# Second expert FFN: slots that carry the residual row, and results scattered straight into the output

## The diff under test

In the second FFN the slots hold 257 values in place of 129: the normalized row, the token's number, and the row of X. For that X and XNI become one tile, whose row is scattered whole; the first FFN scatters its first 129 values. The filling of the slots is written row by row, now for the residual part as well, and its count of transfers goes from six to nine. SyncE loads the residual rows of each group into a tile XGX, behind all loads of the normalized rows. VectorE instead of ScalarE takes the second FFN's results from PSUM, and adds XGX to them on the way (`rows_out`). GpSimd scatters the sums to the output itself, with a bounds check that drops the spare rows. The load of BACK, the addition over X and the stores of the output go away in the second FFN; the first is as before.

```diff
--- before.py
+++ after.py
@@ -209,8 +210,8 @@
         pow16 = sb("pow16", [P, EXPERTS])
         slot_base = sb("slot_base", [P, EXPERTS])
 
-        X = sb("X", [P, TILES, D])
-        XNI = sb("XNI", [P, TILES, ROW])
+        XNI = sb("XNI", [P, TILES, ROW + D])
+        X = XNI[:, :, ROW:ROW + D]
         XN = XNI[:, :, 0:D]
         XNT = sb("XNT", [P, TOKENS])
...
@@ -246,6 +247,7 @@
         TOKEN = arena[:, 0:GTILES * ROW].bitcast(I32).rearrange("p (j d) -> p j d", d=ROW)
         XGT = [arena[:, 4776 + 512 * i:4776 + 512 * (i + 1)] for i in range(2)]
         H = [arena[:, 5800 + 2048 * i:5800 + 2048 * (i + 1)].rearrange("p (f n) -> p f n", f=FC) for i in range(2)]
+        XGX = arena[:, 9920:9920 + GTILES * D].rearrange("p (j d) -> p j d", d=D)
         KR = arena[:, 0:2048]
         ABOVE = [arena[:, 2048 + 1024 * i:2048 + 1024 * (i + 1)].bitcast(BF16) for i in range(3)]
...
@@ -306,7 +308,7 @@
         pos = sb("pos", [P, TILES], I32)
         used = sb("used", [P, 2], I32)
 
-        XS = [dram(f"XS{f}", [SLOTS, ROW]) for f in range(2)]
+        XS = [dram("XS0", [SLOTS, ROW]), dram("XS1", [SLOTS, ROW + D])]
         BACK = dram("BACK", [TOKENS + SLOTS, D])
...
@@ -531,10 +533,17 @@
             sp.wait_ge(arena_zeroed, 1)
             for f in range(2):
                 a, b = FILL_A * P, (FILL_A + FILL_B) * P
-                sp.dma_start(XS[f][0:a, :].rearrange("(p j) d -> p (j d)", p=P), fill_a).then_inc(slots_zeroed, 16)
-                sp.dma_start(XS[f][a:b, :].rearrange("(p j) d -> p (j d)", p=P), fill_b[:, 0:FILL_B * ROW]
-                             ).then_inc(slots_zeroed, 16)
-                sp.dma_start(XS[f][b:SLOTS, :], fill_b[0:SLOTS - b, FILL_B * ROW:]).then_inc(slots_zeroed, 16)
+                sp.dma_start(XS[f][0:a, 0:ROW].rearrange("(p j) d -> p j d", p=P),
+                             fill_a.rearrange("p (j d) -> p j d", d=ROW)).then_inc(slots_zeroed, 16)
+                sp.dma_start(XS[f][a:b, 0:ROW].rearrange("(p j) d -> p j d", p=P),
+                             fill_b[:, 0:FILL_B * ROW].rearrange("p (j d) -> p j d", d=ROW)).then_inc(slots_zeroed, 16)
+                sp.dma_start(XS[f][b:SLOTS, 0:ROW], fill_b[0:SLOTS - b, FILL_B * ROW:]).then_inc(slots_zeroed, 16)
+            sp.dma_start(XS[1][0:a, ROW:ROW + D].rearrange("(p j) d -> p j d", p=P),
+                         fill_a.rearrange("p (j d) -> p j d", d=ROW)[:, :, 0:D]).then_inc(slots_zeroed, 16)
+            sp.dma_start(XS[1][a:b, ROW:ROW + D].rearrange("(p j) d -> p j d", p=P),
+                         fill_b[:, 0:FILL_B * ROW].rearrange("p (j d) -> p j d", d=ROW)[:, :, 0:D]).then_inc(slots_zeroed, 16)
+            sp.dma_start(XS[1][b:SLOTS, ROW:ROW + D], fill_b[0:SLOTS - b, FILL_B * ROW:FILL_B * ROW + D]
+                         ).then_inc(slots_zeroed, 16)
 
             def ffn_io(f):
...
@@ -542,11 +551,26 @@
                 for g in LOADS:
                     e, s0, rows = EGROUPS[g]
                     j, full = ETILE[g], sum(r == P for r in rows)
-                    sp.dma_start(XGI[:, j:j + full, :], XS[f][s0:s0 + full * P, :].rearrange("(j p) d -> p j d", p=P)
+                    sp.dma_start(XGI[:, j:j + full, :], XS[f][s0:s0 + full * P, 0:ROW].rearrange("(j p) d -> p j d", p=P)
                                  ).then_inc(group_loaded[g], 16)
                     if rows[-1] < P:
-                        sp.dma_start(XGI[0:rows[-1], j + full, :], XS[f][s0 + full * P:s0 + full * P + rows[-1], :]
+                        sp.dma_start(XGI[0:rows[-1], j + full, :], XS[f][s0 + full * P:s0 + full * P + rows[-1], 0:ROW]
                                      ).then_inc(group_loaded[g], 16)
+
+                if f == 1:
+                    for g in LOADS:
+                        e, s0, rows = EGROUPS[g]
+                        j, full = ETILE[g], sum(r == P for r in rows)
+                        sp.dma_start(XGX[:, j:j + full, :],
+                                     XS[f][s0:s0 + full * P, ROW:ROW + D].rearrange("(j p) d -> p j d", p=P)
+                                     ).then_inc(residual_loaded[g], 16)
+                        if rows[-1] < P:
+                            sp.dma_start(XGX[0:rows[-1], j + full, :],
+                                         XS[f][s0 + full * P:s0 + full * P + rows[-1], ROW:ROW + D]
+                                         ).then_inc(residual_loaded[g], 16)
+
+                    sp.wait_ge(returned, RETURNS * (f + 1))
+                    return
 
                 sp.wait_ge(returned, RETURNS * (f + 1))
                 back = BACK[0:TOKENS, :].rearrange("(t p) d -> p t d", p=P)
@@ -613,11 +637,6 @@
             sp.wait_ge(pv_step, KB_BASE[NU] * HPI)
             sp.dma_start(W2s[:, :, :, :], W2.rearrange("e (c p) d -> p e c d", p=P)).then_inc(experts_loaded, 16)
             ffn_io(1)
-            ot = out.rearrange("b (t p) d -> p (b t) d", p=P)
-            for g in range(GROUPS):
-                sp.wait_ge(res_ready, g + 1)
-                sp.dma_start(ot[:, 4 * g:4 * g + 4, :], X[:, 4 * g:4 * g + 4, :]).then_inc(out_stored, 16)
-            sp.wait_ge(out_stored, 16 * GROUPS)
...
@@ -681,7 +700,7 @@
             def move_tokens(f):
 
                 if f == 0:
-                    pool.wait_ge(slots_zeroed, 96)
+                    pool.wait_ge(slots_zeroed, 144)
                     step(pool.memset(VALL[:, :, :, :, HD:VW], 1.0))
                     settle()
                     pool.sem_inc(consts_set, 1)
@@ -689,15 +708,21 @@
                     if t == RANKED[RANK_OF[t]][0]:
                         pool.wait_ge(pos_ready, len(RANKED) * f + RANK_OF[t] + 1)
                     pool.indirect_dma_start(out=XS[f][:, :], out_offset=bass.IndirectOffsetOnAxis(ap=pos[:, t:t + 1], axis=0),
-                                            in_=XNI[:, t, :], in_offset=None).then_inc(scattered, 16)
+                                            in_=XNI[:, t, 0:(ROW, ROW + D)[f]], in_offset=None).then_inc(scattered, 16)
 
                 for g, (e, s0, rows) in enumerate(EGROUPS):
                     pool.wait_ge(group_loaded[g], 16 * (1 + (rows[-1] < P)) * (f + 1))
                     pool.wait_ge(y_ready, len(EGROUPS) * f + g + 1)
                     for j, r in enumerate(rows, ETILE[g]):
-                        pool.indirect_dma_start(out=BACK[:, :],
-                                                out_offset=bass.IndirectOffsetOnAxis(ap=TOKEN[0:r, j, D:ROW], axis=0),
-                                                in_=XG[0:r, j, :], in_offset=None).then_inc(returned, 16)
+                        at = bass.IndirectOffsetOnAxis(ap=TOKEN[0:r, j, D:ROW], axis=0)
+                        if f == 0:
+                            pool.indirect_dma_start(out=BACK[:, :], out_offset=at,
+                                                    in_=XG[0:r, j, :], in_offset=None).then_inc(returned, 16)
+                        else:
+
+                            pool.indirect_dma_start(out=out.rearrange("b t d -> (b t) d"), out_offset=at,
+                                                    in_=XG[0:r, j, :], in_offset=None,
+                                                    bounds_check=TOKENS - 1, oob_is_err=False).then_inc(returned, 16)
 
             move_tokens(0)
...
@@ -948,7 +973,7 @@
                 act.wait_ge(logit_ready, f + 1)
                 act.activation(ex[:, :, :], r8a[:, :, :], ACT.Exp).then_inc(exp_ready, 1)
                 if f == 0:
-                    act.wait_ge(slots_zeroed, 96)
+                    act.wait_ge(slots_zeroed, 144)
                 for g in range(GROUPS):
                     k = bk.read(act, ("keyrow", f, g))
...
@@ -969,8 +994,7 @@
                     act.copy(XG[:, j:j + full, :], y[:, 0:full, :]).then_inc(h_ready, 1)
                     if rows[-1] < P:
                         act.copy(XG[0:rows[-1], j + full, :], y[0:rows[-1], full, :]).then_inc(h_ready, 1)
-                    h_count[0] += 1 + (rows[-1] < P)
-                    act.wait_ge(h_ready, h_count[0])
+                    act.wait_ge(h_ready, H_COUNT[g])
                     act.sem_inc(act_freed, 1)
                     act.sem_inc(y_ready, 1)
 
@@ -984,7 +1008,7 @@
                             act.wait_ge(ps_ready, bk.index[("yT", f, g - 2)] + 1)
                         act.activation(H[g % 2][:, c, 0:n], PS[:, k, 0:n], ACT.Relu,
                                        bias=b1T[:, FC * e + c:FC * e + c + 1]).then_inc(act_freed, 1)
-                    if g not in (0, TAIL):
+                    if f == 0 and g not in (0, TAIL):
                         rows_back(g - 1)
                     k = bk.read(act, ("yT", f, g))
...
@@ -1697,32 +1723,53 @@
                         dve.tensor_scalar(H[g % 2][:, c, 0:n], PS[:, k, 0:n], b1T[:, FC * e + c:FC * e + c + 1], 0.0,
                                           ALU.add, ALU.max).then_inc(dve_freed, 1)
 
+                def rows_out(g):
+                    e, s0, rows = EGROUPS[g]
```

(66 more changed lines are left out.)

## The program it belongs to

```python
x = x + attn_a(layernorm(x))
x = x + ffn(layernorm(x))
x = x + attn_b(layernorm(x))
x = x + ffn(layernorm(x))
return x

def ffn(x):
    tokens = x.reshape(T, D)                      # T = 2048, D = 128
    final_e = route(tokens, router_w)             # one of 8 experts; at most 320 tokens in each but expert 0
    for e in range(E):
        h = relu(tokens @ W1[e] + b1[e])          # 512 wide
        y = h @ W2[e] + b2[e]
        out = out + where(final_e == e, y, 0)
```

## Where the time went without the edit

| | |
|---|---|
| median of three runs | 854.29 us (849.95 to 855.67) |
| the profiled execution | 849.51 us, span in the trace 846.7 us, mean granted TensorE clock 0.938 |
| busy | PE 681.6 us (81%), VectorE 642.9 (76%), ScalarE 482.7 (57%), GpSimd 446.3 (53%) |
| the first FFN's scatter to slots | begins at 66.79 us |
| the second FFN | results are scattered from 786.40 us on, the last scatter is issued at 834.65 |

### Its profile

How to read it: one execution, slowest core, us unless ns; L and a number is a source line. 1 busy time by engine, 2 the same in 40 slices (tenths; PEclk the granted TensorE clock), 3 DMA queues, 4 the chain that set the end, 5 groups by cost and what they waited for, 6 DMA issues and landing times. The chain is left out here.

```text
span 846.7 us, 18016 instructions
## 1 busy us (share of the span) xinstructions
PE 681.6 (81%) x5942; PEld 373.0 (44%) x5942; DVE 642.9 (76%) x1906; ACT 482.7 (57%) x1020; POOL 446.3 (53%) x800
## 2 busy tenths in 40 slices
PE   5973896588887997997898898898798798846992
PEld 4752473243443443443444444444344344632671
DVE  4378131797999999999999999999999992784231
ACT  4346133377765776676676676676676677253231
POOL 4406575075888876555455455455555541016663
PEclk9985899689999999999999999999999999976996
DMA  8900511466000521400300310210120003301514
GB/s 244 339 2 32 146 49 35 139 196 109 2 2 2 122 90 57 81 1 2 73 10 2 67 16 1 60 23 2 45 38 2 2 2 101 101 7 46 146 41 121
DMA packets 48755, 54.06 MB, mean 64 GB/s; under 512 B 4997, under 2 KB 37813, under 8 KB 48405
## 3 DMA queue, kind: packets, MB, share of 16 engines
q1 hardware_dynamic: 45268, 46.37, 21.3%
q0 software_dynamic: 3392, 6.51, 2.4%
HBM read 27.52 MB, written 19.84 MB: 56 GB/s over the span
## 5 line engine op out<-in xcount | busy, mean ns | idle before, releaser
L1797 DVE MAX8 top<-W1s 128x8 f32<-128x1024 f32 (+7 forms) x256 | 194.4, 759 | 8.9
L1094 ACT ACTIVATE W2s<-PS 128x512 f32<-128x512 f32 x288 | 168.9, 595 | 49.6 <-PE PS L1156 46.8
L1799 DVE MATCH_REPLACE8 W1s<-top,W1s 128x1024 f32<-128x1024 f32 (+7 forms) x256 | 190.1, 742 | 0.0
L1156 PE MATMUL PS<-arena 128*128 128x256 bf16 (+7 forms) x896 | 180.8, 282 | 1.9 <-DMA arena<-in_L_attn_a_W_k_dram 1.9
L1812 DVE CUSTOM_DVE_ANT_0 larger<-PS,GAIN 128x512 bf16<-128x512 f32 (+7 forms) x256 | 108.6, 448 | 23.2 <-PE PS L1156 12.5
L1156 PE MATMUL PS<-W2s,VA 128*9 128x128 f32 x2304 | 110.7, 275 | 12.2 <-ACT W2s L1094 11.2
L1102 ACT ACTIVATE GAIN<-PS 128x512 f32<-128x512 f32 (+4 forms) x176 | 91.4, 519 | 37.5 <-DVE mx L1812 23.8
L1156 PE MATMUL PS<-ident_b,BIAS 128*128 128x512 bf16 x288 | 110.7, 384 | 2.3 <-ACT W2s L1094 2.0
L1156 PEld LDWEIGHTS PS<-arena 128*128 128x128 bf16 (+1 forms) x896 | 85.4, 109 | 47.2 <-issue 3.0
L698 POOL DMA_INDIRECT BACK<-arena x74 | 70.4, 951 | 39.7 <-issue 21.7
L817 POOL CAST mh<-mx 128x4 bf16<-128x4 f32 x64 | 12.9, 201 | 132.4 <-DVE mx L1812 132.1
(11 more groups left out here) (205 smaller groups left out, 1188.8 us busy)
## 6 DMA issues: line engine op xcount, KB each, us to landing
arena<-stacks SPq DMA_DIRECT2D x32, 192.0 KB
W1s<-in_L_ffn_W_dram SPq DMA_DIRECT2D x2, 2048.0 KB, 8.9
big<-big SPq DMA_DIRECT2D x32, 128.0 KB, 2.4
stacks<-arena SPq DMA_DIRECT2D x8, 384.0 KB, 2.9
XS<-arena SPq DMA_DIRECT2D x2, 1290.0 KB, 13.7
XNI<-BACK SPq DMA_DIRECT2D x8, 256.0 KB, 3.9
stacks<-arena SPq DMA_DIRECT2D x8, 256.0 KB, 3.3
arena<-XS SPq DMA_DIRECT2D x14, 129.0 KB, 2.8
```

Source lines behind the costliest of these rows:

```text
L1094: act.activation(PROB[n % 4], PS[:, 4 + n % 2, :], ACT.Exp, scale=HD ** -0.5).then_inc(prob_ready, 1)
L1156: return pe.matmul(out_, lhsT, rhs, start=start, stop=stop, skip_group_check=True)
L1797: dve.max(top8[:, :], kv).then_inc(top_step, 1)
L1799: dve.match_replace(kv, top8[:, :], kv, TAKEN).then_inc(top_step, 1)
```

## Expected

The prediction took the kernel's end to be bound by a chain through memory (last scatter, loads of BACK, additions, stores); 854.3 - 9.6 + 1.5 + 0.7 + 0.3 = 847.2, forecast as 847.0 us, range 841.5 to 853.0.

## On the chip

The edit cost 0.53% of the run time.

| | before | after |
|---|---|---|
| median of 20 runs | 851.28 us (848.47 to 855.67) | 855.75 us (854.58 to 859.42) |
| ratio | | 1.0053, 95% interval 1.0041 to 1.0065 |
| span of the profiled execution | 846.7 us | 853.6 us |

The account below looks back on a forecast made before the run.

Parts of the forecast that it names:

- That the program ends as soon as the last scatter of results has landed: Kernel's end: the program ends once the last scatter has landed, near 836.9 us, taking 9.6 us off the path.
- That the filling moves at 258 GB/s and costs 1.5 us: Early slot filling: 6.6 MB at 258 GB/s takes about 25 us, lands near 57 us, and costs 1.5 us.
- the strongest way to a slower kernel: Early slot filling: at 180 GB/s or less it lasts until 68 us, delays ranking by 11 us and gives 856.
- That the loads of the residual rows come too late by 0.7 us: Second FFN: first residual lands near 797 us, but VectorE wants it before its 795.62 token copy; about 0.7 us lost.
- That slot rows twice as long cost 0.3 us at the last landing: Second FFN's scatters to slots: rows twice as long delay the last landing by 0.3 us.
- That GpSimd issues its scatters as fast as before: GpSimd's scatters: their issue stays as it is, with no term in the sum.
- VectorE's additions: Second FFN: the additions on VectorE fit into its idle time, with no term in the sum.

## Looking back

### Why the prediction was wrong

The kernel was predicted to become faster, 847.0 us with a range of 841.5 to 853.0, and it became slower, 855.75 against 851.28 us. The forecast started from 854.3 us, the median of three runs; over 20 runs it is 3 us less, and this hides 3 us of the error. **The main cause is the filling of the second FFN's wide slots, early in the kernel.** It writes pieces of 512 and 516 bytes into rows of 1028 bytes, at 142 to 176 GB/s, lands at 63.8 us where the filling landed at 42.88 before, and the first FFN's ranking waits for it: VectorE stood idle for 5.9 us. The end of the kernel, which was to give 9.6 us, gave 2.1. With the wait for the wide slots taken away alone the kernel took 850.72 us, with the same bytes written in long pieces 850.53, both level with the 850.34 of the kernel before; and the kernel before with the slow filling added and nothing else changed took 855.01 against 851.6, though its profile shows only 2.6 of these 3.4 us as VectorE's wait. Had the end given 9.6 us, the kernel would have become faster even so (an estimate from these terms, 848 us).

- **That the program ends as soon as the last scatter of results has landed, which takes 9.6 us off the path.** This is the first step that failed. The landing, the load of BACK and the stores were read rightly as one chain, but that chain was not the only one that ran to the end. GpSimd's DRAIN at the end of the program ends 9.7 us after the start of its last scatter, before and after, and it had been hidden: it ended at 844.4 us of 846.7. The end became 2.1 us shorter. With the last six scatters left out the drain ended 9.2 us from the start of the last one that was left, though VectorE worked until 839.3 us; with the loads of BACK put back behind the landing the span ended 9.9 us from the start of the last scatter, as without them. The chain of waits shows only what ended last, and no wait on a hidden end.
- **That the filling moves at 258 GB/s and costs 1.5 us.** The mechanism was right, and so was its place (ScalarE's key rows, which started at 57 us); the size was not. The rate was taken from the kernel's last stores, 512-byte pieces that follow each other in memory, at a DMA share of 0.85, and given to all 6.6 MB. In fact the first FFN's 2.2 MB went at about 400 GB/s, and the second FFN's 4.4 MB at about 165. The first FFN's rows lie one behind the other, and they are probably still written in long pieces: the kernel's DMA packets rise by 8928, from 48755 to 57683, and 4288 slots written in three short pieces each would add 12864 (the 4288 residual rows that are now loaded and the 4096 rows of BACK and of the output that are no longer moved nearly cancel). VectorE lost 5.9 us in the changed kernel's profile, and 3.4 to 3.5 in three later ones. The Trainium skill's page "DMA: Bandwidth & Descriptors", section "How a descriptor splits into AXI transactions", has the vendor's account that a transaction which reads must start at a 256-byte boundary, so that a piece which starts off one needs a transaction more. Here the pieces are read 516 bytes apart in SBUF and written into rows 1028 bytes apart, so most of them start off such a boundary. The slow rate at a full DMA share fits that but does not show it; no run here tells the alignment from the gaps between the pieces. The filling was also named as the strongest way to a slower kernel, at 180 GB/s or less, with a stall of 11 us and 856 us in all. That 855.75 was measured is luck: the stall was 5.9 us, and the gain of the end that it was to eat was 2.1 us and not 9.6.
- **That the loads of the residual rows come too late by 0.7 us.** The wait is there, the loss is not. VectorE stood 1.41 us for the first residual rows, and its token copy, which TensorE's next group needs, came at 805.98 us. It was still in time. TensorE's groups followed each other at the old distance of 5.25 us, with 0.03 us lost, and from its first to its last transposes in the second FFN it took 45.40 us in both kernels. VectorE's and TensorE's work after the change, and TensorE's before:

```profile
805.13 0.42 DVE L1732 TENSOR_TENSOR arena<-PS,arena 128x256 f32<-128x256 f32 x1 [1.41 <-DMA arena<-XS]
...
805.98 0.49 DVE L1713 COPY arena<-PS 128x320 f32<-128x320 f32 x1 [0.23 <-DVE arena L1735]
```

```profile
799.17 4.50 PE PS L1182 x16
...
804.42 4.53 PE PS L1182 x16
...
809.70 4.50 PE PS L1182 x16
```

```profile
790.33 4.50 PE PS L1156 x16
...
795.58 4.50 PE PS L1156 x16
...
800.83 4.50 PE PS L1156 x16
```

- **That slot rows twice as long cost 0.3 us at the last landing.** The size was right, but only half of it lies there. The last scatter to slots landed in 2.44 us where it had taken 2.30, the first load of rows behind it took 2.30 in place of 2.15, and TensorE's first group began 0.3 us later after that scatter. Before the change, then after it:

```profile
779.73 2.30 DMA XS<-XNI,pos
...
782.47 2.15 DMA arena<-XS
```

```profile
788.30 2.44 DMA XS<-XNI,pos
...
791.18 2.30 DMA arena<-XS
```

- **That GpSimd issues its scatters as fast as before.** Nearly: 0.98 us each after and 0.96 before. With this another 0.2 us were lost between TensorE's last transposes and the last scatter. VectorE's additions, 0.42 and 0.27 us for a group, fit into its idle time, as predicted.

The 6.9 us between the two profiled spans are made up of 5.9 us of stall, 0.5 besides up to the first scatter, 1.8 from the first scatter to the attention, 0.3 in the attention and 0.5 in the second FFN, less 2.1 at the end. With the three terms that belong to the change the sum is 851.3 + 5.9 + 0.5 - 2.1 = 855.6; 855.75 was measured. That this fits so closely is in part luck, since the stall is that of one execution.

The 1.8 us stay open. From the first scatter to the attention the kernel before took 114.30 us, and 114.35 with the slow filling added. All six profiles of kernels with wide slots were longer, 114.7 to 118.0 us. The longest was the one with the filling in long pieces, which had no stall, so this loss comes without the stall too. The granted clock of this stretch was 0.81 in the kernel before and 0.78 in that longest one, but 0.81 also in the shortest of the six. Whether the wider rows of X have a part in this no run here shows.

TensorE's granted clock over a run was between 0.921 and 0.943 in the runs of the two kernels without the stall, and their times went from 846.96 to 858.37 us. By the terms above they should lie 1.6 us under the kernel before, and their medians do not show it. Their best times, 847.38 and 846.96, lie 1.7 and 2.1 us under the best of 19 runs of the kernel before, 849.06. The intervals of the ratios (0.9978 to 1.0035, 0.9967 to 1.0011) take in both no gain and one of 1.6 us, which is a ratio of 0.9981. Whether the change would win with the filling mended stays open at this size.
